# Graph attention with residual and norm: plain loads for the first four tiles, a third split block of the mix, the norm on VectorE

### What does this kernel compute?

```python
# x: (8, 1024, 128) f32, adj: (8, 1024, 1024) int32, a_k: (128, 1)
def _edge_scores(h, a_k):
    e = jnp.einsum('bid,bjd->bij', h * a_k[:, 0], h)
    return jax.nn.leaky_relu(e, negative_slope=0.2)
scores = jnp.where(adj == 1, e_0, NEG_INF)       # NEG_INF = -9e15
scores = jnp.where(adj == 2, e_1, scores)        # and so for 3 and 4
...
alpha = jax.nn.softmax(scores, axis=-1)
y = x + jnp.einsum('bij,bjd->bid', alpha, h)     # h is x
out = (y - mean(y)) / sqrt(var(y) + 1e-5)        # over the last axis
```

### Which lines change?

The masks of tiles 0 to 3 no longer come by the adding DMA. Their adj is loaded by plain transfers, and GpSimd makes the mask from it, for odd tiles only when VectorE has masked a tile before. Key blocks 1, 2 and 3 are split by GpSimd instead of 2 and 3, and block 1 moves behind block 7 in the mix. The last step of the norm goes from GpSimd to VectorE in all groups, with mean and reciprocal deviation as scalars; the negated mean is no longer computed. The norm runs at step offset 18 instead of 16 and the store at 20 instead of 18.

```diff
--- before.py
+++ after.py
@@ -60,17 +60,17 @@
 
     TURN, REST = 2, 11
-    MIX, BACK, NORM, STORE = 6, 11, 16, 18
+    MIX, BACK, RSTD, NORM, STORE = 6, 11, 16, 18, 20
     CHECK = 1
     END = G * (NG - 1) + STORE + 1
     LAST_G = NG - 1
     PAIR = 2 * P
-    LATE = G // 2
-    MIX_ORDER = (0, 1, 4, 5, 6, 7, 2, 3)
+    LATE = 1
+    MIX_ORDER = (0, 4, 5, 6, 7, 1, 2, 3)
     OLD = TB - 1
-    RA, AHEAD = 8, 4
+    RA, AHEAD, STAGED = 8, 4, 4
     XS, X_AHEAD = 4, 13
     with ExitStack() as ctx:
@@ -85,7 +85,7 @@
         edges = sb("edges", [P, RA, N], BF16)
         no_edges = sb("no_edges", [P, 2, N], BF16)
-        adj_sb = sb("adj_sb", [P, 2, N], I32)
+        adj_sb = sb("adj_sb", [P, STAGED, N], I32)
         leaky = sb("leaky", [P, P * TB * (TB + 1) // 2])
         masked = sb("masked", [P, 2, N])
         probs = sb("probs", [P, 2, N])
@@ -131,7 +131,6 @@
         aux = psum("aux", [P, HALF])
         adj_loaded = [sem(f"adj_loaded{i}") for i in range(RA // 2)]
-        adj_first_loaded = sem("adj_first_loaded")
         a_loaded = sem("a_loaded")
         a_rest_loaded = sem("a_rest_loaded")
         x_first_loaded = [sem(f"x_first_loaded{i}") for i in range(2)]
@@ -140,7 +139,8 @@
         last_stored = sem("last_stored")
         consts_ready = sem("consts_ready")
         consts_step = sem("consts_step")
-        first_cleared = sem("first_cleared")
+        staged = [sem(f"staged{i}") for i in range(3)]
+        mask_ready = sem("mask_ready")
         cleared = [sem(f"cleared{i}") for i in range(RA // 2)]
         no_edges_ready = sem("no_edges_ready")
         xT_ready = sem("xT_ready")
@@ -222,6 +222,10 @@
             return n // XS + (n % XS > 0)
+        def adj_nth(q):
+
+            return q // (RA // 2) + (q % (RA // 2) >= STAGED // 2)
+
         def x_turned_in(s):
             n, half = s // TB + 1, s % TB // G
@@ -265,7 +269,10 @@
             for half in range(2):
                 sp.dma_start(x_sb[:, 0, half * G:(half + 1) * G], x_b[0][:, half * G:(half + 1) * G]) \
                     .then_inc(x_first_loaded[half], 16)
+            sp.dma_start(adj_sb[:, 0], adj_p[0][:, 0]).then_inc(staged[0], 16)
             sp.dma_start(x_sb[:, 1], x_b[1]).then_inc(x_loaded[1], 16)
+            sp.dma_start(adj_sb[:, 1], adj_p[0][:, 1]).then_inc(staged[1], 16)
+            sp.dma_start(adj_sb[:, 2:4], adj_p[1]).then_inc(staged[2], 16)
             for k, a in ((1, a_1), (2, a_2), (3, a_3)):
                 sp.dma_start(a_sb[:, k:k + 1], a).then_inc(a_rest_loaded, 16)
             sp.wait_ge(no_edges_ready, 1)
@@ -329,24 +336,29 @@
             nc.gpsimd.affine_select(out=ident[:], in_=ident[:], compare_op=ALU.not_equal, fill=1.0, base=0,
                                     pattern=[[-1, P]], channel_multiplier=1).then_inc(consts_ready, 1)
+            def make_mask(t):
+
+                pool.wait_ge(staged[min(t, 2)], 16)
+                if t % 2:
+                    pool.wait_ge(masked_ready, t // 2 + 1)
+                nc.gpsimd.tensor_scalar(edges[:, t], adj_sb[:, t], -1.0, 1.0, ALU.add, ALU.mult).then_inc(mask_ready, 1)
+
             def add_edges(q):
                 slot = q % (RA // 2)
-                pool.wait_ge(cleared[slot], 16 * (q // (RA // 2) + 1))
+                pool.wait_ge(cleared[slot], 16 * adj_nth(q))
                 nc.gpsimd.dma_start(edges[:, 2 * slot:2 * slot + 2], adj_p[q], accum_op=ALU.add) \
                     .then_inc(adj_loaded[slot], 16)
-            pool.wait_ge(first_cleared, 1)
-            nc.gpsimd.dma_start(edges[:, 0], adj_p[0][:, 0], accum_op=ALU.add).then_inc(adj_first_loaded, 16)
-            pool.wait_ge(cleared[0], 16)
-            nc.gpsimd.dma_start(edges[:, 1], adj_p[0][:, 1], accum_op=ALU.add).then_inc(adj_loaded[0], 16)
-            for q in range(1, RA // 2):
+            for q in range(STAGED // 2, RA // 2):
                 nc.gpsimd.memset(edges[:, 2 * q:2 * q + 2].bitcast(F32), NO_EDGES).then_inc(cleared[q], 16)
             nc.gpsimd.memset(no_edges[:].bitcast(F32), NO_EDGES).then_inc(no_edges_ready, 1)
-            for q in range(1, RA // 2):
-                if q == 1:
-                    pool.wait_ge(x_loaded[1], 16)
-                add_edges(q)
+            make_mask(0)
+            add_edges(STAGED // 2)
+            make_mask(1)
+            add_edges(STAGED // 2 + 1)
+            make_mask(2)
+            make_mask(3)
             def split_low_u(n, half):
@@ -387,14 +399,12 @@
                 b = g % 2
                 pool.wait_ge(moments_ready, G * g + k.stop)
-                if g >= 1:
-
-                    pool.wait_ge(normed_ready, g if g < LAST_G - 1 else g - 1)
-                nc.gpsimd.tensor_scalar(negmean[:, b, k], moments[:, b, k, 0], -1.0, 0.0, ALU.mult, ALU.add) \
-                    .then_inc(norm_step, 1)
+                if g >= 2:
+
+                    pool.wait_ge(normed_ready, g - 1)
                 nc.gpsimd.tensor_scalar(rstd[:, b, k], moments[:, b, k, 1], EPS, 1.0, ALU.add, ALU.mult) \
                     .then_inc(norm_step, 1)
-                pool.wait_ge(norm_step, 3 * nth + 2)
+                pool.wait_ge(norm_step, 2 * nth + 1)
                 nc.gpsimd.tensor_tensor(rstd[:, b, k], rstd[:, b, k], minus_half[:, k], ALU.pow).then_inc(norm_step, 1)
             def check_batch(n):
@@ -412,17 +422,6 @@
                 pool.wait_ge(odd_step, 6 * n + 5)
                 nc.gpsimd.tensor_tensor(odd[:], odd[:], uneven[:], ALU.add).then_inc(odd_step, 1)
-            def norm(g):
-                b = g % 2
-                find_rstd(g, g, slice(0, G))
-                pool.wait_ge(norm_step, 3 * g + 3)
-
-                pool.wait_ge(stored[b], 16 * (g // 2) + 16)
-                for k in range(G):
-                    ins = nc.gpsimd.tensor_scalar(normed[:, b, k], y[:, b, k], negmean[:, b, k:k + 1],
-                                                  rstd[:, b, k:k + 1], ALU.add, ALU.mult)
-                ins.then_inc(normed_ready, 1)
-
             def step(s):
                 for n, half in x_turned_in(s - 2):
                     split_low_u(n, half)
@@ -431,9 +430,9 @@
                 g, at = divmod(s - MIX, G)
                 if at < G - LATE and 0 <= g < LAST_G:
                     split_late(g, at)
-                g, at = divmod(s - NORM, G)
+                g, at = divmod(s - RSTD, G)
                 if at == 0 and 0 <= g < LAST_G - 1:
-                    norm(g)
+                    find_rstd(g, g, slice(0, G))
                 if s % TB == CHECK and TB <= s - CHECK <= T:
                     check_batch(s // TB - 1)
                 if s % 2 == 0 and RA // 2 <= (s + AHEAD) // 2 < T // 2:
@@ -818,10 +817,10 @@
             def mask_old(t):
                 J, slot = t % TB, t % 2
-                if t == 0:
-                    dve.wait_ge(adj_first_loaded, 16)
+                if t < STAGED:
+                    dve.wait_ge(mask_ready, t + 1)
                 else:
-                    dve.wait_ge(adj_loaded[t // 2 % (RA // 2)], 16 * (t // RA + 1))
+                    dve.wait_ge(adj_loaded[t // 2 % (RA // 2)], 16 * adj_nth(t // 2))
                 if t >= 2:
                     dve.wait_ge(probs_ready, t - 1)
@@ -879,6 +878,17 @@
                 dve.wait_ge(stats_ready, t + 1)
                 nc.vector.bn_aggr(moments[:, g % 2, k], stats[:, k]).then_inc(moments_ready, 1)
+            def norm(g, nth, tiles):
+
+                b = g % 2
+                dve.wait_ge(norm_step, 2 * nth + 2)
+
+                dve.wait_ge(stored[b], 16 * (g // 2) + 16)
+                for k in tiles:
+                    ins = nc.vector.tensor_scalar(normed[:, b, k], y[:, b, k], moments[:, b, k, 0:1],
+                                                  rstd[:, b, k:k + 1], ALU.subtract, ALU.mult)
+                ins.then_inc(normed_ready, 1)
+
             def low_h(n, half):
                 cols = slice(half * HALF, (half + 1) * HALF)
                 nc.vector.tensor_tensor(h_lo[:, n % 2, cols], turned[:, half] if n == 0 else aux[:],
@@ -902,8 +912,6 @@
                                         probsT_hi[:, g % 2, :, i].bitcast(F32), ALU.subtract) \
                     .then_inc(probsT_lo_ready, 1)
-            nc.vector.memset(edges[:, 0].bitcast(F32), NO_EDGES).then_inc(first_cleared, 1)
-            nc.vector.memset(edges[:, 1].bitcast(F32), NO_EDGES).then_inc(cleared[0], 16)
             dve.wait_ge(xT_ready, 2)
             nc.vector.tensor_copy(h_hi[:, 0, HALF:N], turned[:, 1]).then_inc(first_h_right_ready, 1)
             dve.wait_ge(a_loaded, 16)
@@ -943,6 +951,9 @@
                     split_low_probs(s - TURN)
                 if rest is not None:
                     find_moments(rest)
+                g, at = divmod(s - NORM, G)
+                if at == 0 and 0 <= g < LAST_G - 1:
+                    norm(g, g, range(G))
             steps(step)
@@ -951,17 +962,6 @@
                 for stage in (residual, gather_stats, find_moments):
                     for t in tiles:
```

(17 more changed lines are left out.)

### What did one profiled run look like?

How to read it: one execution, slowest core, us unless ns; L and a number is a source line. 1 busy time by engine, 2 the same in 40 slices (tenths; PEclk the granted TensorE clock), 3 DMA queues, 4 the chain that set the end, 5 groups by cost and what they waited for, 6 DMA issues and landing times.

```text
span 269.2 us, 5013 instructions
## 1 busy us (share of the span) xinstructions
PE 253.4 (94%) x1557; PEld 210.4 (78%) x1557; DVE 239.3 (89%) x609; ACT 212.1 (79%) x385; POOL 216.8 (81%) x291
## 2 busy tenths in 40 slices
PE   7956999999999999999999999999999999999990
PEld 6745788788878788787878788787878788778770
DVE  2947979897889999899989999899999999999564
ACT  3584989888797979887898979987898979778610
POOL 8253586958979998999989998999989998967572
PEclk9995999999999999999999999999999999999997
DMA  5689999899689999899898999899898889920112
GB/s 138 96 92 184 192 220 182 142 150 221 125 143 181 166 168 176 154 216 183 170 156 174 164 165 183 155 222 175 174 157 167 122 139 195 100 60 4 39 41 78
DMA packets 30154, 40.17 MB, mean 149 GB/s; under 512 B 1968, under 2 KB 18352, under 8 KB 30128
## 3 DMA queue, kind: packets, MB, share of 16 engines
q0 software_dynamic: 8720, 16.78, 56.6%
q1 hardware_dynamic: 21264, 23.07, 25.1%
q10 hardware_dynamic: 144, 0.00, 0.0%
HBM read 37.75 MB, written 4.19 MB: 156 GB/s over the span
## 4 chain that ended last, share of the span: by engine, by line
PE 75%; DVE 10%; DMA 7%; issue 5%; ACT 1%; SPq 0%; DVEq 0%
PE turned L547 18%; PE S L523 16%; PE mix L574 9%; PE S L531 8%; PE mix L582 6%; PE mix L580 6%; PE mix L581 6%; DMA x_sb<-in_x_dram 4%; DMA edges<-in_adj_dram 3%; DVE probsT_lo L901 3%; DVE masked L842 2%; PE aux L613 2%; PE aux L484 2%; DVE masked L830 1%; PE S L574 1%
## 5 line engine op out<-in xcount | busy, mean ns | idle before, releaser
L547 PE MATMUL turned<-ident,probs 128*128 128x128 f32 x512 | 78.0, 276 | 6.2 <-DVE probsT_lo L901 4.3
L730 ACT ACTIVATE probs<-masked,negmax 128x1024 f32<-128x1024 f32 x64 | 73.2, 1144 | 11.2 <-DVE negmax L842 11.0
L547 PEld LDWEIGHTS turned<-ident,probs 128*128 128x128 f32 x512 | 62.1, 142 | 24.6 <-DVE probsT_lo L901 10.0
L842 DVE CUSTOM_DVE_ANT_0 masked<-leaky,edges,oldmin 128x896 f32<-128x896 f32 (+6 forms) x56 | 62.5, 1117 | 1.3
L722 ACT ACTIVATE leaky<-S 128x896 f32<-128x896 f32 (+7 forms) x63 | 40.8, 647 | 20.8 <-PE S L531 15.6
L901 DVE TENSOR_TENSOR probsT_lo<-turned,probsT_hi 128x512 fp32r<-128x512 f32 x64 | 43.8, 684 | 9.3 <-ACT probsT_hi L740 9.0
L816 DVE SCALAR_TENSOR_TENSOR leaky<-S,leaky 128x896 f32<-128x896 f32 (+7 forms) x63 | 45.7, 725 | 4.0 <-ACT leaky L722 4.0
L336 POOL DMA_DIRECT2D edges<-in_adj_dram x31 | 37.5, 1257 | 11.8 <-DMA edges<-no_edges 6.8
L740 ACT CAST probsT_hi<-turned 128x512 fp32r<-128x512 f32 x64 | 38.4, 600 | 5.6 <-PE turned L547 5.1
L367 POOL TENSOR_TENSOR late_lo<-probsT,late_hi 128x512 fp32r<-128x512 f32 x30 | 39.9, 1331 | 2.5
L830 DVE CUSTOM_DVE_ANT_0 masked<-S,edges 128x128 f32<-128x128 f32 (+6 forms) x56 | 38.1, 680 | 3.8 <-DMA edges<-in_adj_dram 3.8
(11 more groups left out here) (95 smaller groups left out, 482.2 us busy)
## 6 DMA issues: line engine op xcount, KB each, us to landing
edges<-in_adj_dram POOLq DMA_DIRECT2D x31, 512.0 KB, 8.4
edges<-no_edges SPq DMA_DIRECT2D x28, 512.0 KB, 4.1
out_dram<-normed SPq DMA_DIRECT2D x15, 256.0 KB, 3.7
x_sb<-in_x_dram SPq DMA_DIRECT2D x7, 512.0 KB, 6.7
x_sb<-in_x_dram SPq DMA_DIRECT2D x2, 256.0 KB, 3.4
edges<-in_adj_dram POOLq DMA_DIRECT2D x2, 256.0 KB, 8.6
out_dram<-normed SPq DMA_DIRECT2D x2, 128.0 KB, 2.2
a_sb<-in_L_gnn_a_dram SPq DMA_DIRECT2D x3, 0.5 KB, 8.5
```

The lines of the kernel that those rows point to most:

```text
L547: mm = nc.tensor.transpose(turned[:, half, k * P:(k + 1) * P], probs[:, t % 2, j * P:(j + 1) * P], ident[:])
L730: nc.scalar.activation(probs[:, t % 2], masked[:, t % 2], ACT.Exp, bias=negmax[:, c:c + 1], scale=-1.0, accum_out=rowsum[:, c:c + 1]).then ...
L842: nc.vector.tensor_tensor_reduce(masked[:, slot, new], leaky_cols(J, J * P, N), edges[:, t % RA, new], -BIG, oldmin[:, slot:slot + 1] if J ...
```

### What were the times without the change?

| what | value |
|---|---|
| time of the profiled execution | 271.1 us |
| its span | 269.2 us |
| TensorE busy | 253.4 us (94%) |
| VectorE busy | 239.3 us (89%) |
| ScalarE busy | 212.1 us (79%) |
| GpSimd busy | 216.8 us (81%) |
| chain that ended last | TensorE 75%, VectorE 10%, DMA 7%, issue 5%, ScalarE 1% |
| GpSimd split, high part (L365) | 983 ns, 30 of them |
| GpSimd split, low part (L367) | 1331 ns, 30 of them |
| GpSimd norm of one tile (L422) | 464 ns, 56 of them |

### Did it help?

Slower: a run takes 8.4% more time than it did.

The changed kernel takes 297.18 us (median of 4 runs, 292.85 to 299.31), the kernel before, run beside it, 271.51 us. The ratio is 1.0843 (95% interval 1.0798 to 1.0889), by which the change costs 22.9 us of 271.5. The four runs lie further apart than those of the other kernels here, and the ratio stands on the two fastest of them (292.85 and 295.79 us), while the profile is of the one of 299.31 us. The forecast was 274 us with a range of 266 to 281.

A forecast was written before the change was run, and what follows sets the result against it. The prediction took TensorE and VectorE together to bound the steady part. From 271.4 us it took 1.5 at the start and 0.3 at the end and added about 5 net in the middle: 274.5, given as 274 us, range 266 to 281.

The forecast's parts named there:

- VectorE has 0.65 us free for each group of four tiles: Steady part, 60 to 188 us: VectorE busy 122.4 of 128 us, 5.6 us free in about 34 tiles.
- the norms do not fit in: Middle, 14 groups: of four norms' 1.06 us on VectorE, about 0.4 us per group is not absorbed, 6 us.
- The prediction's 7 us: Middle: norms not absorbed on VectorE cost 6 us, more like 7 as free time lies partly where VectorE waits.
- four norms take 1.06 us: Price of the norms on VectorE, from eight taking 2.13 us there; 15 us over 14 groups.
- GpSimd comes out even and the third split costs nothing: GpSimd, each group: loses four norm operations of 0.46 us, gains one split of 2.3 us, about even.
- TensorE's 2.5 us hides: Mix: a third split block saves TensorE 0.17 us in each of 15 groups, 2.5 us, hidden behind VectorE.
- The sum: Whole kernel: 271.4 us, less 1.5 at the start and 0.3 at the end, plus about 5 in the middle, 274.5.
- The 0.3 us at the end: End of the kernel: a gain of 0.3 us, entered in the total without a derivation.
- the loads gain 1 to 2 us at the start: Start: plain loads land before the third tile's 20.3 us; GpSimd masks at about 2 us a tile; gain 1 to 2.
- The way to the other side: Middle: GpSimd's new order shortens long maskings, about 3 us per eight tiles; 267 us. Faster by over 0.3%: 0.33.

### Why was the prediction wrong?

The main cause: the norm on VectorE stands still while GpSimd has one of its splits under way. In the changed kernel a norm of one tile took 712 ns on the average and up to 1,467, against 333 to 343 ns at the end of the kernel before, on an engine that had almost no free time; every norm of more than 400 ns ended just behind a split of GpSimd. With 3 pieces of 41 columns read and 123 written, and no other change but a clearing of 0.9 us at the start, the norm took 364 to 400 ns and the kernel 279.2 us. By the ratios to the kernel before, 1.026 in place of 1.084, this is 15.8 of the 22.9 us lost. Of the other 7.1 us, 4.3 came from moving the norm in this form alone, and 2.8 from adding the third split block and the plain loads to that.

What GpSimd did in the kernel before under the eight norms from which the prediction took its price:

```profile
264.19 0.70 POOL L398 TENSOR_TENSOR rstd<-rstd,minus_half 128x2 f32<-128x2 f32 x1
```

- **That VectorE has 0.65 us free for each group of four tiles and that the norms do not fit in**: right. With the norm alone moved, in the shapes of 3 x 41 and 123 columns, the kernel still took 276.0 us, 4.3 us more than before by the ratio 1.0157, though each norm was about 0.05 us longer in them. The prediction's 7 us for this was somewhat high.
- **That four norms take 1.06 us**: this is the step that failed. The price came from the last eight norms of the kernel before, at 263 to 265 us, and under these GpSimd had no split. It did work there, but only on 2 columns at a time, and such operations do not hold a norm up: with the norm alone moved to VectorE, six norms began and ended while one was under way, and took 341 to 347 ns. In the middle, GpSimd is busy for 91 to 92% of the time before and 81 to 86% after, mostly with operations of 0.6 to 1.5 us. There, in the changed kernel, four norms kept VectorE busy for 2.6 us on the average (41.5 us for 64); the norm at 133.06 us lasted 1.46 us and ended 0.08 us behind GpSimd's split. With the norm alone moved, the kernel took 287.1 us, and 276.0 with the shapes of 3 x 41 and 123 columns: 11 us for the stand-still alone.
- **That GpSimd comes out even and the third split costs nothing**: right for the sum of GpSimd's busy time (216.8 and 221.6 us), wrong for the time. From the norm alone on VectorE to the whole change the ratio goes from 1.056 to 1.084, 7.6 us (with the loads, which give 1.0 us back), with the mean norm growing from 568 to 712 ns; with norms in the shapes of 3 x 41 and 123 columns the same step, from 1.016 to 1.026, is 2.8 us. So the third block costs mainly by what it does to the norms, about 5 us. With the norm left on GpSimd it costs 12 us (ratios 0.996 and 1.041) in another way: GpSimd is then full, busy for 60.9 of the 64 us from 124 to 188, and makes 66% of the chain.
- **That TensorE's 2.5 us hides**: right in that it does not show in the time. TensorE was off the chain for the most part after the change (21% in place of 75%). Whether the 2.5 us were saved is not shown: in no kernel with the third block did TensorE make more than 36% of the chain, and with the norm on GpSimd TensorE was busy for 253.6 us with the third block and 252.7 without it.
- **The sum**: it put about 5 us in the middle where its own terms, 7 us for the norms with TensorE's saving hidden, give 7, so 276.6 us in place of 274.5. The 0.3 us at the end stands on no row.
- **That the loads gain 1 to 2 us at the start**: right in size. The third tile's masking started at 17.9 us in place of 20.3; the loads alone gave 270.3 us, ratio 0.9964, which is 1.0 us. In the changed kernel most of the 2.4 us was given back by the ninth tile (masked from 40.6 us in place of 41.1), but with the loads alone that tile came at 38.8 us, so that the loads did not give it back. A mask took GpSimd 1.04 to 1.52 us, not the 2 us that the estimate had.
- **The way to the other side**, that the long maskings would get shorter under the new order on GpSimd: they did in part (the one of 256 columns at 130.8 us took 0.48 us, and 2.55 at the like place before; all 56 together 55.9 us in place of 62.5). But part of the delay only moved: the maskings of 512 columns took 1,424 ns on the average in place of 962. That shared memory is the reason stands on no row. The 6.6 us gained were far outweighed, as the norms lost more than three times that. The prediction saw in the profile before that an operation of VectorE took longer beside GpSimd's work, 2.55 us for 256 columns, and did not ask whether the operation that it was about to add would be held up as well. That question also sets the range, whose upper bound of 281 us left no room for it.

### What carries over to other kernels?

Take the price of an operation that is moved to VectorE from a stretch where GpSimd is as busy as in the place that it moves to; the tail of this kernel, where GpSimd had operations on 2 columns only, gave half the price (333 to 343 ns against a mean of 712). Where GpSimd works nearly all the time, as here for 81 to 86% of the middle, count for a short `tensor_scalar` between SBUF tiles on VectorE the rest of a wide GpSimd operation as well; beside splits of 512 columns it took up to 1,467 ns here. Or try other shapes of source and target: with 3 x 41 and 123 columns it took 363 to 402 ns always, though the runs do not show which property of the shapes did it. And when one engine is relieved, see what fills it again: here a split block in place of the norm was even in busy time only.

### What did the runs show of the hardware?

- A 128x128 fp32 scalar operation on VectorE took 333 to 343 ns at the end of the kernel before and up to 1,467 ns beside GpSimd's splits of 512 columns; with 3 x 41 columns read and 123 written it took 363 to 402 ns always. The plain form was only about 0.05 us quicker at this size, so that it could gain 3 us over 64 norms and lost 24.
- GpSimd's operations on 2 or 4 columns, 0.7 to 1.0 us long, did not hold it up: six norms that began and ended while one was under way took 341 to 347 ns.
- The statistics of one tile (259 to 295 ns) and the residual, which reads PSUM and SBUF (315 to 354 ns), kept their length in every kernel, with GpSimd busy for 66% of the span (the norm alone moved) up to 87% (the norm back on GpSimd). The masking that reads two SBUF tiles did not: 0.48 to 2.57 us for 256 columns, and in the changed kernel 2.62 us for 896 columns (1.15 us at the least) at 13.9 us, while GpSimd made the masks of the first tiles.
